# The first stage's order, the layers' head written out, and some rotary additions and products on VectorE

## The edit

In the first stage every engine's list has another order: butterfly stages of UP and DOWN are spread otherwise over the chain, the fillers on PE stand elsewhere and in other numbers, and the last products of both sums over hidden units are interleaved with the products that feed them. In the layers, the loop's rounds n = -2, -1 and 0 are replaced on each engine by a list written out; in it four `rotate` (0 K 0, 1 Q 0, 1 Q 1, 3 K 1) and two `scale_to_one` (0 K 0, 3 K 0) are on DVE. The clearing of `val` moves from DVE to POOL, and that of a column of `x0` to the causal stage. The rounds from n = 1 on are as before. The lists of ACT, and the rest of PE's in the layers, are of the same kind and left out of the diff below.

```diff
-            def project(c):
-
-                for j, (bank, read) in enumerate(((k_ps, lowed), (v_ps, kv_done), (r_ps, gated))):
-                    if c == 0:
-                        pe.wait_ge(blended, j + 1)
-                    else:
-                        if j == 1:
-                            keep_busy(2 if c == 1 else 3)
-                        pe.wait_ge(read, c)
-                    pe.matmul(bank[:], w_kvr[:, j, c * P:(c + 1) * P], mixed_in[:, j, :],
-                              start=True, stop=True).then_inc(kvr, 1)
+            def project(c, j):
+
+                bank, read = ((k_ps, lowed), (v_ps, kv_done), (r_ps, gated))[j]
+                if c == 0:
+                    pe.wait_ge(blended, j + 1)
+                    if j == 1:
+                        pe.wait_ge(xa_out, 1)
+                else:
+                    pe.wait_ge(read, c)
+                pe.matmul(bank[:], w_kvr[:, j, c * P:(c + 1) * P], mixed_in[:, j, :],
+                          start=True, stop=True).then_inc(kvr, 1)
+
+            def add_out(c):
+
+                pe.wait_ge(out_done, c + 1)
+                mm = pe.matmul(o_ps[:], w_o[:, c, :], out_c[:, c, :], start=(c == 0), stop=(c == HCH - 1))
+                if c == HCH - 1:
+                    mm.then_inc(o_done, 1)
+
+            def add_down(half, weights, c):
+
+                pe.wait_ge(hid_done, half * HCH + c + 1)
+                mm = pe.matmul(y_ps[:], weights[:, c, :], hid[:, c, :], start=(c == 0), stop=(c == HCH - 1))
+                if c == HCH - 1:
+                    mm.then_inc(y_done, 1)
...
-                partners(UP, n)
-
             pe.wait_ge(xa_tok, 1)
             for t in range(TILES):
                 turn = pe.transpose(v_ps[:, t * P:(t + 1) * P], z3[:, t, :], shared.ident[:])
             turn.then_inc(z_turned, 1)
+            partners(UP, 0)
+            lns.turn_back(pe, 2)
+            partners(UP, 1)
+            pe.wait_ge(kvr_in, 16)
+            project(0, 0)
+            project(0, 1)
+            project(0, 2)
+            project(1, 0)
+            keep_busy(1)
+            project(1, 1)
+            project(1, 2)
+            project(2, 0)
+            partners(UP, 2)
+            keep_busy(3)
+            project(2, 1)
+            keep_busy(4)
+            project(2, 2)
+            project(3, 0)
+            project(3, 1)
+            partners(DOWN, 2)
             partners(UP, 3)
-            lns.turn_back(pe, 2)
+            pe.wait_ge(wo_in, 16)
+            add_out(0)
+            add_out(1)
+            project(3, 2)
+            keep_busy(4)
             partners(UP, 4)
-
-            pe.wait_ge(kvr_in, 16)
-            pe.wait_ge(xa_out, 1)
-            project(0)
+            add_out(2)
+            keep_busy(1)
             partners(UP, 5)
-            project(1)
-            partners(UP, 6)
-            project(2)
-            project(3)
-
-            pe.wait_ge(wo_in, 16)
-            for c in range(HCH):
-                keep_busy((0, 2, 5, 1)[c])
-                pe.wait_ge(out_done, c + 1)
-                mm = pe.matmul(o_ps[:], w_o[:, c, :], out_c[:, c, :], start=(c == 0), stop=(c == HCH - 1))
-            mm.then_inc(o_done, 1)
+            add_out(3)
+            partners(DOWN, 3)
             pe.wait_ge(xb_done, 1)
             lnf.turn_in(pe, 0, xb)
-            partners(DOWN, 2)
-            keep_busy(2)
+            partners(UP, 6)
+            partners(DOWN, 4)
+            keep_busy(1)
             lnf.turn_back(pe, 0)
-            turn_up()
-            partners(DOWN, 3)
-            keep_busy(1)
-
+            partners(DOWN, 5)
             pe.wait_ge(cm_in, 16 * 3)
+            pe.wait_ge(blended_c, 1)
+            up(0, c_k, mixed_c[:, 0, :])
             pe.wait_ge(blended_c, 2)
             pe.matmul(tok_ps[:], c_r[:], mixed_c[:, 1, :], start=True, stop=True).then_inc(cr_done, 1)
-            up(0, c_k, mixed_c[:, 0, :])
             up(1, c_k, mixed_c[:, 0, :])
-            partners(DOWN, 4)
+            add_down(0, c_v, 0)
             up(2, c_k, mixed_c[:, 0, :])
+            add_down(0, c_v, 1)
             up(3, c_k, mixed_c[:, 0, :])
-            for c in range(HCH):
-                if c == 2:
-                    partners(DOWN, 5)
-                pe.wait_ge(hid_done, c + 1)
-                mm = pe.matmul(y_ps[:], c_v[:, c, :], hid[:, c, :], start=(c == 0), stop=(c == HCH - 1))
-            mm.then_inc(y_done, 1)
+            add_down(0, c_v, 2)
+            add_down(0, c_v, 3)
             partners(DOWN, 6)
-
             pe.wait_ge(xd_done, 1)
             pe.wait_ge(sig_done, 1)
             lnf.turn_in(pe, 1, xd)
-            keep_busy(2)
+            turn_up()
             partners(DOWN, 7)
+            keep_busy(1)
+            partners(DOWN, 8)
             lnf.turn_back(pe, 1)
             pe.wait_ge(up_out, 1)
             pe.wait_ge(xnf_out, 1)
             up(0, shared.w_up, xnf[:])
             up(1, shared.w_up, xnf[:])
-            partners(DOWN, 8)
+            pe.wait_ge(fly_steps[DOWN], HCH * STAGES)
+            add_down(1, shared.w_down, 0)
             up(2, shared.w_up, xnf[:])
+            add_down(1, shared.w_down, 1)
             up(3, shared.w_up, xnf[:])
-            pe.wait_ge(fly_steps[DOWN], HCH * STAGES)
-            for c in range(HCH):
-                pe.wait_ge(hid_done, HCH + c + 1)
-                mm = pe.matmul(y_ps[:], shared.w_down[:, c, :], hid[:, c, :], start=(c == 0), stop=(c == HCH - 1))
-            mm.then_inc(y_done, 1)
+            add_down(1, shared.w_down, 2)
+            add_down(1, shared.w_down, 3)
 
...
+            def shift(stream, shifted, j, first_rest, out_sem, shifted_sem):
+
+                k = first_rest + j
                 act.wait_ge(out_sem, 1)
-                for j in range(shifted.shape[1]):
-                    k = first_rest + j
-                    act.activation(shifted[:, j, :], out[:, 0:T], ACT.Copy, scale=rest[:, k:k + 1]).then_inc(shifted_sem, 1)
+                act.activation(shifted[:, j, :], stream[:, 0:T], ACT.Copy, scale=rest[:, k:k + 1]).then_inc(shifted_sem, 1)
...
             dve.memset(eps2[:], 2 * K_EPS).then_inc(doubles, 1)
             dve.wait_ge(rows_in, 16)
             lns.statistics(dve, 0, rows)
-            dve.wait_ge(ident_in, 16)
-            dve.tensor_copy(shared.identb[:], shared.ident[:]).then_inc(ident_b, 1)
             lns.normalise(dve, 0, rows, z1)
             dve.wait_ge(lns.hat_done, TILES)
             lns.statistics(dve, 1, z1)
             dve.wait_ge(vec_in, 16)
-            dve.tensor_scalar(rest[:], vec[:, C_MIX:C_MIX + 5], -1.0, 1.0, ALU.mult, ALU.add).then_inc(rest_done, 1)
-            stage(UP, 0)
+            dve.tensor_tensor(shared.down_bias[:], vec[:, C_CON:C_CON + 1], vec[:, C_DOWN_BIAS:C_DOWN_BIAS + 1], ALU.add).then_inc(biases, 1)
             lns.normalise(dve, 1, z1, z2)
             dve.wait_ge(lns.hat_done, 2 * TILES)
             dve.wait_ge(gb_in, 16)
             dve.tensor_tensor(z1[:], z2[:], row_gb[:, 0:1, :].to_broadcast([P, TILES, P]), ALU.mult).then_inc(scaled, 1)
             dve.wait_ge(scaled, 1)
             dve.tensor_tensor(z3[:], z1[:], row_gb[:, 1:2, :].to_broadcast([P, TILES, P]), ALU.add).then_inc(xa_tok, 1)
-            stage(UP, 1)
             dve.wait_ge(xa_tok, 1)
             lns.statistics(dve, 2, z3)
+            stage(DOWN, 0)
+            dve.wait_ge(vec_in, 16)
+            dve.tensor_scalar(rest[:], vec[:, C_MIX:C_MIX + 5], -1.0, 1.0, ALU.mult, ALU.add).then_inc(rest_done, 1)
+            lns.normalise(dve, 2, z3)
+            stage(UP, 0)
+            dve.wait_ge(time_exp, 3)
+            dve.tensor_scalar(doubled[:], timed[:, 1, :], 2.0, None, ALU.mult).then_inc(doubles, 1)
+            stage(DOWN, 1)
+            blend(xn, late, mixed_in, 0, 0, late_out, blended)
+            blend(xn, late, mixed_in, 1, 0, late_out, blended)
+            blend(xn, late, mixed_in, 2, 0, late_out, blended)
+            clamp_keys(0)
+            stage(UP, 1)
+            dve.wait_ge(time_exp, 3)
+            accumulate(0)
+            clamp_keys(1)
+            weigh(0)
+            invert(0)
+            accumulate(1)
             stage(UP, 2)
-            lns.normalise(dve, 2, z3)
+            weigh(1)
+            clamp_keys(2)
+            invert(1)
+            accumulate(2)
+            clamp_keys(3)
+            weigh(2)
+            invert(2)
+            accumulate(3)
+            weigh(3)
             stage(UP, 3)
-            blend(xn, late, mixed_in, 0, late_out, blended)
+            invert(3)
             stage(UP, 4)
-            dve.wait_ge(time_exp, 3)
-            clamp_keys(0)
+            stage(DOWN, 2)
             stage(UP, 5)
-            dve.tensor_scalar(doubled[:], timed[:, 1, :], 2.0, None, ALU.mult).then_inc(doubles, 1)
-            for c in range(HCH):
-                accumulate(c)
-                if c + 1 < HCH:
-                    clamp_keys(c + 1)
-                weigh(c)
-                invert(c)
```

(311 more changed lines are left out.)

176 lines of the change are left out of this document (133 added, 43 removed).

## The program it belongs to

```python
# ln(x) = (x - mean) / sqrt(var + 1e-5), then * g + b where given

# first stage: RWKV block, then butterfly FFN
x = ln(x); xn = ln(x) * g + b; xx = shift_by_one_token(xn)
xk, xv, xr = (xn * mix + xx * (1 - mix) for mix in (mix_k, mix_v, mix_r))
k = exp(minimum(xk @ Wk, 60)); v = xv @ Wv; r = xr @ Wr          # 128 -> 512
wk, wkv = scan(k, k * v, decay, first)                             # along the tokens
x = x + (sigmoid(r) * wkv / (wk + 1e-8)) @ Wo
x = x + sigmoid(xr2 @ Wr2) + silu(xk2 @ Wk2) @ Wv2                 # channel mix
x = x0 + x;  h = butterfly(ln(x) @ W_exp + b, up); h = gelu(h + up_bias)
x = x + butterfly(h, down) @ W_con + b                             # 9 stages each, 512 wide

# causal attention, 16 heads of 64
x = x + causal_attention(ln(x))

# six layers on ln(x), windows of 32 tokens, 16 heads of 64
for i in range(6):
    q, k, v = split(shift_tokens(x) @ Wqkv[i])
    q, k = l2norm(q) * qs[i], l2norm(k) * ks[i]
    q = q * cos * scale + rotate_half(q) * sin * scale
    k = k * cos / scale + rotate_half(k) * sin / scale
    x = softmax(mask(q @ k.T * 8)) @ v @ Wo[i] + x
    a, gate = split(ln(shift_tokens(x)) @ W1[i] + b1[i])
    x = a * gelu(gate) @ W2[i] + b2[i] + x
```

## The kernel as it stood

| | |
|---|---|
| median of 3 runs (range) | 685.5 us (681.97 to 686.09) |
| the profiled execution's own time | 688.52 us |
| its span on the slowest core (all cores) | 686.7 us (673.2 to 686.7) |
| busy in the span: PE, DVE, ACT, POOL | 599.7, 529.1, 420.6, 419.6 us |
| first stage, from the timeline | 0 to 112.4 us |
| causal attention | 112.4 to 219.8 us |
| layers | from 220.1 us |
| PE and POOL busy in 224 to 232, 232 to 240, 240 to 248 us | 6.78, 5.59, 4.05 and 2.45, 7.89, 8.00 us |
| DVE busy in the same | 5.63, 6.06, 3.86 us |
| PE busy in 264 to 272 us | 7.93 us |
| granted clock of PE in 64 to 72, 72 to 80, 80 to 88, 240 to 248 us | 0.79, 0.70, 0.87, 0.50 |

### Profiler output for the unedited kernel

One profiled execution on the slowest core, in us unless ns is written; L12 is line 12 of the kernel. 1 busy time (PEld: TensorE's weight loads), 2 busy tenths in 40 slices (PEclk: granted clock), 3 DMA queues, 4 the chain that ended last, 5 costly groups with the idle time before them and its releaser, 6 DMA issues. The chain is left out here.

```text
span 686.7 us, 22269 instructions; the slowest of 8 cores (673.2 to 686.7 us)
## 1 busy us (share of the span) xinstructions
PE 599.7 (87%) x8506; PEld 387.3 (56%) x8506; DVE 529.1 (77%) x1145; ACT 420.6 (61%) x903; POOL 419.6 (61%) x335
## 2 busy tenths in 40 slices
PE   1786787999996769999999899899989998999875
PEld 0432233675654236767575666576756665666664
DVE  2799644778884767898988697888989898889832
ACT  1552465888884346676766476666676666667641
POOL 1013100133131699889899788998998799888901
PEclk9999799999999779999999999999999999999987
DMA  8930002000000211315141424242423433222300
GB/s 196 314 121 1 0 0 85 3 1 2 2 0 1 54 45 52 78 50 168 51 130 41 144 63 126 64 144 74 113 78 89 130 76 114 57 72 51 83 4 9
DMA packets 24296, 49.59 MB, mean 72 GB/s; under 512 B 4800, under 2 KB 8640, under 8 KB 23296
## 3 DMA queue, kind: packets, MB, share of 16 engines
q1 hardware_dynamic: 23232, 47.11, 24.0%
q10 hardware_dynamic: 960, 1.06, 0.6%
HBM read 22.85 MB, written 0.26 MB: 34 GB/s over the span
## 5 line engine op out<-in xcount | busy, mean ns | idle before, releaser
L2027 POOL TENSOR_TENSOR lay_rn<-lay_n2c,all_minus_half 128x16 f32<-128x16 f32 x48 | 139.7, 2910 | 23.0 <-DVE lay_n2c L1835 21.8
L2036 POOL TENSOR_TENSOR lay_qka<-lay_qkc,lay_qks 128x512 f32<-128x512 f32 x96 | 121.1, 1273 | 23.3 <-DVE lay_qks L1819 23.2
L1385 PE MATMUL lay_b<-all_w_qkv,all_x 128*128 128x512 f32 x192 | 100.0, 634 | 9.5 <-DVE lay_val L1961 3.8
L2047 POOL TENSOR_TENSOR all_w_heads<-lay_qka,lay_rn 128x512 f32<-128x512 f32 x96 | 98.6, 1047 | 0.0
L1654 ACT ACTIVATE lay_sq<-lay_b 128x512 f32<-128x512 f32 x96 | 57.6, 602 | 34.0 <-DVE lay_qks L1819 30.7
L1819 DVE TENSOR_TENSOR lay_qkc<-lay_b,tab_cos 128x512 f32<-128x512 f32 x96 | 65.7, 684 | 8.0 <-POOL lay_qka L2036 3.7
L1438 PE MATMUL lay_b<-all_ident,all_w_heads 128*128 128x128 f32 x384 | 54.8, 283 | 17.5 <-POOL all_w_heads L2047 17.5
L1438 PEld LDWEIGHTS lay_b<-all_ident,all_w_heads 128*128 128x128 f32 x384 | 46.8, 146 | 35.5 <-POOL all_w_heads L2047 24.3
L1819 DVE TENSOR_TENSOR lay_qks<-lay_b,tab_sin 128x512 f32<-128x512 f32 x96 | 65.4, 681 | 0.0
L1829 DVE TENSOR_REDUCE lay_n<-lay_sq 128x16 f32<-128x1024 f32 x48 | 57.9, 1206 | 8.9 <-ACT lay_sq L1654 8.6
L1202 POOL TENSOR_TENSOR cau_probs<-cau_probs,cau_rtotal 128x128 f32<-128x128 f32 (+1 forms) x32 | 18.9, 612 | 70.2 <-DVE cau_rtotal L1140 70.2
(11 more groups left out here) (225 smaller groups left out, 1276.3 us busy)
## 6 DMA issues: line engine op xcount, KB each, us to landing
lay_val<-lay_v_tok SPq DMA_DIRECT2D x144, 128.0 KB, 2.4
all_w_qkv<-w_qkv SPq DMA_DIRECT2D x6, 1536.0 KB, 6.9
lay_val<-lay_v_tok SPq DMA_DIRECT2D x94, 64.0 KB, 2.0
all_w_o<-w_o SPq DMA_DIRECT2D x6, 512.0 KB, 4.4
all_w_heads<-w_heads SPq DMA_DIRECT2D x1, 2048.0 KB, 12.2
all_w<-w SPq DMA_DIRECT2D x6, 341.0 KB, 4.1
all_w<-w SPq DMA_DIRECT2D x6, 192.0 KB, 4.7
rwkv_w_kvr<-w_kvr SPq DMA_DIRECT2D x1, 768.0 KB, 14.5
```

The lines of the kernel that those rows point to most:

```text
L1385: pe.matmul(ps[PROJ[w][m % 2][j]][:], x0[:, at:at + P], w_qkv[:, l % 2, c0:c0 + BANK], start=True, stop=True).then_inc(proj[w][j], 1)
L2027: pool.tensor_tensor(rn[:, m % 2, w, :], n2c[:, m % 2, w, :], shared.minus_half[:, 0:HEADS], ALU.pow).then_inc(rnorm[w], 1)
L2036: pool.tensor_tensor(cut(qka[:, w, :], j), cut(qkc[:, w, :], j), cut(qks[:, w, :], j), ALU.add).then_inc(rotated[w][j], 1)
L2047: pool.tensor_tensor(heads(qkr[:, m % 2, w, :])[:, :, j * HALF:(j + 1) * HALF], cut(qka[:, w, :], j), rn[:, m % 2, w, :].unsqueeze(2).to_b ...
```

## On the chip

The kernel now needs 2.5% less time.

The kernel takes 667.92 us (median), where before it took 685.01 us beside it: ratio 0.9749, 95% interval 0.9705 to 0.9792, 17.1 us faster. The clock that is granted to TensorE is given as a share of 2.4 GHz: 0.50 is 1.2 GHz.

A forecast was written before the change was run, and what follows sets the result against it. It took waits, not work, in the first stage and the layers' first 45 us to be recoverable: 685.5 - 7 - 5 - 9 = 664.5 us. New waits put the likeliest at 666 us, range 656 to 678.

The forecast's parts named there:

- the front of the first stage: First stage up to the chunks' end: reordered butterfly stages and identity copy start the chunks some 9 us earlier, 7 us kept.
- The tail of the first stage: First stage's tail: filler products (3.62 us) and four closing accumulations (3.60 us) shortened or interleaved, taken as 5 us.
- The layers' head: First 45 us of the layers: memset wait (3.8 us) and GpSimd work (7.2 us) removed, 9 of 11 us reaching TensorE.
- The allowance of 1.5 us for new waits: Whole kernel: some new waits behind fixed orders move the sum of 664.5 us to a likeliest 666 us.
- The wait of 3.32 us: First stage: butterfly stage's wait, said to hold up VectorE's third normalisation, with the first blend only at 29.78 us.
- two stages then stand between them, so 7 us are left: First stage's chunks: starting some 9 us earlier, with two butterfly stages among them, they keep 7 us at their end.
- 9 of 11 us pass: Layers' head: of 3.8 us memset wait and 7.2 us GpSimd work, 9 us reach TensorE; some waiting moves to VectorE.
- The rival, that new strict orders and the low clock would eat the gain: First stage: TensorE waits behind partners and fillers, 1.2 GHz lasts longer; 693 us; slower by over 1% given 0.05.
- The 8 us that the rival added: First stage: loss from TensorE's waits and longer low clock, beyond taking back the 21 us, giving 693 us.

## Afterwards

### Why the prediction was right, and which terms were mis-sized

It said 666 us, 656 to 678, and the kernel takes 667.9 us. It summed three terms, 21 us: 7 us in the front of the first stage, 5 us in its tail, 9 us in the layers' head, less 1.5 us for new waits. The mean core gained 16.0 us. The main cause of the gain is the first stage's order: that stage alone in the old kernel took the time to 674.2 us, ratio 0.984 or 10.8 us, and the layers' head alone to 681.1 us, ratio 0.995 or 3.2 us.

- **The front of the first stage, said 7 us: right mechanism, over-sized; 4.4 us.** It argued that a butterfly stage, which waits for its weights, stood in front of a normalisation and that the chunks would start some 9 us earlier. (The wait of 3.32 us that it read stood in front of the second normalisation, not the third; and ahead of the chunks stand four butterfly stages where there were six, as two of the other butterfly came in front.) They started 8.0 us earlier in the mean (34.7 to 26.6 us), and at their end 4.4 us were left (65.8 to 61.4 us). Putting the first butterfly stage and the bf16 copy of the identity back in front cost 3.9 us at the first stage's end, so this front carries through. On the way to the residual sum another 0.4 us went (2.96 us from the last reciprocal's end before, 3.34 us after). The step that failed is "two stages then stand between them, so 7 us are left": the stretch grew by 3.65 us (31.13 to 34.78 us), of which two stages of 1.12 us are 2.2 us. The rest, 1.4 us, is contention that the new order made and the prediction put at nothing: the gate of chunk 1 came so late on ScalarE that two products of GpSimd met the two scans of VectorE, which took 1.78 and 2.21 us and not 1.2 us. With that gate moved ahead on ScalarE both scans took 1.2 us and the stretch was 33.20 us.
- **How the two engines block each other.** On the slowest core the numerator ran on GpSimd from 43.65 to 44.92 us; the scan began at 44.22 us and took 1.78 us, as if it had stood still until 44.9 us and then run its 1.2 us. The quotient then began at 44.88 us, took 2.18 us instead of 1.27 us and ended at 47.06 us; the second scan, begun at 45.93 us, ended 1.08 us behind that. Beside a reciprocal, which reads one tile, neither was slower (3.35 and 1.27 us). The Trainium skill, "SBUF — State Buffer" (SBUF is the on-chip memory in which the tiles lie), section "SBUF: two separate sides", says that a VectorE instruction with two SBUF inputs and a GpSimd instruction that reads SBUF share a pair of ports under an exclusive lock, so that the one that starts first holds it for its whole length and the other blocks; by that rule each would end one whole length behind the other's end, and the trace agrees to within some 0.2 us (the ends came 1.1, 1.05 and 1.1 us behind, where the lengths alone are 1.2, 1.27 and 1.2 us).
- **The tail of the first stage, said 5 us: right direction, under-sized; 6.3 us** from the residual sum to the end (38.8 to 32.5 us in the mean). It named the filler products before a turn (their 3.62 us were read at the low clock; on core 1 they took 2.95 us) and the four closing accumulations. The stretch from the start of the normalising step to the turn, where the fillers stood, gave 2.2 us (3.6 to 1.4 us), and the closing stretch from the second residual sum to the end 0.9 us. It left out two others: the normalising step itself began 0.9 us sooner behind the sum, and the channel mix from `mixed_c` to the second sum gave 2.3 us (11.7 to 9.4 us). In its place before stood a table load of 1.28 us, a butterfly product between the projections and the accumulations behind all of them; the runs do not divide the 2.3 us among these, and the stretches of the tail are read from the traces: no run put back one of them alone. At an equal granted clock (0.89 from 64 to 80 us) the tail is 5.7 us shorter, so 0.6 us of the 6.3 goes with the clock.
- **The layers' head, said 9 us: 7.0 us, then 5.8 us over the layers.** It argued that 3.8 us of memsets and part of the 7.2 us of GpSimd's work reach TensorE. From the causal stage's end to the first pair's last sum the kernel before took 70.9 us and now takes 63.9 us. With the four rotary additions and two products back on GpSimd it was 66.9 us: moving them is worth 3.1 us. The other 3.9 us are the memsets' wait: TensorE's first projection begins 0.99 us behind the causal stage and not 4.94 us. The step that failed is that 9 of 11 us pass: of the 7.2 us of GpSimd's work under half does. VectorE is fuller there (21.9 of the first 24 us on core 5, 16.9 us with the six on GpSimd), and one of the moved products took 1.74 us on it, beside an addition on GpSimd, where GpSimd takes 1.05 us for one. That the rounds behind the head, whose lists are the same, lost 1.3 us was not foreseen.
- **The allowance of 1.5 us for new waits** stood without a reason. New losses were 0.4 us in front of the residual sum and 1.3 us in the later rounds, so its size is near, by luck.
- **What it did not have: the slowest core.** The time is that of the slowest of eight. Before, the first stage ended between 104.7 and 111.7 us. Up to some 4 us of this spread are the loads that the stage in the front waited for (its operations began at 13.5 to 17.9 us). The rest is mostly on two cores, 0 and 3, which took 94.1 to 94.2 us from there to the stage's end, the others 90.7 to 91.6 us; TensorE's granted clock was 0.69 and 0.75 on these two from 64 to 80 us, 0.86 to 0.89 on the others. After, the stage ended between 96.3 and 98.3 us: its slowest end moved by 13.4 us where the mean moved by 10.3 us. The terms had been read on the slowest core, with late loads and the low clock, in an execution of 688.5 us where the median was 685.0 us. That the time still moved by 17.1 us, more than the mean core's 16.0 us, made up for a part of the over-sized terms; that part of the hit is luck.
- **The rival, that new strict orders and the low clock would eat the gain, did not come about.** On the whole the clock rose: from 0.69 to 0.89 before to 0.89 or 1.00 after in 64 to 80 us, and in the first 8 us behind the causal stage from 0.57 to 0.64 before to 1.00 after, on every core; it was lower on some cores in 40 to 64 us (down to 0.86, before to 0.93) and in 80 to 88 us (0.89 on four cores, before 0.87 and 0.98 on two). Without any filler it fell to 0.72 to 0.82 in 40 to 64 us, the first stage was 2.1 us longer, and the time was the same, 667.6 us, as the layers took 3.1 us less. The 8 us that the rival added had no row behind them, and no run shows them.

### What to carry to other kernels

A step that waits for a load should not stand in an engine's list in front of a chain that does not need it: here it cost, with a small copy, some 4 us on the mean core, and it handed the spread of the loads' landing to the end of a stage, where the slowest of eight cores counts. When work moves between VectorE and GpSimd, or one is re-ordered against the other, look which instructions that read two tiles then run side by side; of 7.2 us of work taken off the fuller engine 3.1 us came through. Read a stage's gain on all cores, from the same operation in each timeline, and at what granted clock, before it is added up.

### What the runs showed that was not expected

The layers' rounds behind the head are not the same, though their lists are: the third pair's attention sum came 34.6 to 36.3 us behind the second's before, 35.2 to 40.2 us after. In the kernel after, TensorE stands still inside one run of 64 score products, always in front of the last 18, on six of the eight cores, for 1.2 to 2.9 us, with nothing in the profile that it waits for; the two cores without it (0 and 6) have the shortest stretches, 35.2 and 35.5 us. On core 3, with the longest, the granted clock also fell to 0.50 behind the stop. Core 1:

```profile
298.22 0.71 PE L1516 MATMUL lay_b<-lay_kT,lay_qT 64*32 64x64 f32 x46
301.81 0.38 PE L1516 MATMUL lay_b<-lay_kT,lay_qT 64*32 64x64 f32 x18 [2.88 <-issue]
```

Without the 15 fillers of the first stage this stop was gone and the stretch was 34.6 us on all eight cores; in the kernel before a stop of 1.2 to 1.8 us stood one round later, in front of a projection, on six cores. It may go by the place in the instruction stream, or with the load of a layer's weights (the DMA share was 0.55 in 300 to 304 us); no run isolates either, and it stays open. The Trainium skill, "Runtime: NRT & Kernel Launch", section "Instruction fetch mechanics", says that instructions are streamed in blocks and that crossing a block is mostly hidden; no run here shows whether these stops are such crossings.
